# One piece of packed weights instead of two on GpSimd, seven instead of six on VectorE

### Which function is being tuned?

```python
low = W_packed & 15
high = W_packed >> 4 & 15
idx = jnp.stack([low, high], axis=-1).reshape(N, -1)
vals = NVFP4_LUT[idx]          # 0, .5, 1, 1.5, 2, 3, 4, 6 and their negatives
vals = vals.reshape(N, K // block, block) * scales[:, :, None]
...
gate = jnp.einsum('th,nh->tn', xt, Wg)
up = jnp.einsum('th,nh->tn', xt, Wu)
gelu = jnp.tanh(0.7978845608028654 * (gate + 0.044715 * gate ** 3)) * gate * 0.5 + gate * 0.5
out = jnp.einsum('tn,hn->th', gelu * up, Wd)
```

### Which lines change?

Two constants change. GpSimd decodes piece 0 alone, VectorE pieces 1 to 7. All loops over pieces, the counts of their semaphores and the addresses follow from the constants. SyncE's queue still loads piece 1 into GpSimd's second buffer, which nobody reads then.

```diff
 F1_CHUNKS, F2_CHUNKS, F3_CHUNKS = 16, 6, 17
 CH = 3 * EC * P
-POOL_PIECES, DVE_PIECES = 2, 6
+POOL_PIECES, DVE_PIECES = 1, 7
 RING = 3
```

### Where does the old version spend its time?

One profiled execution on the slowest core, in us unless ns is written; L12 is line 12 of the kernel. 1 busy time (PEld: TensorE's weight loads), 2 busy tenths in 40 slices (PEclk: granted clock), 3 DMA queues, 4 the chain that ended last, 5 costly groups with the idle time before them and its releaser, 6 DMA issues. The chain is left out here.

```text
span 2203.6 us, 27072 instructions
## 1 busy us (share of the span) xinstructions
PE 1636.9 (74%) x10018; PEld 959.6 (44%) x10018; DVE 1438.5 (65%) x3114; ACT 737.8 (33%) x1187; POOL 294.7 (13%) x365
## 2 busy tenths in 40 slices
PE   5021777599898777776796667589998868875888
PEld 3021554322254654554454445422255644553644
DVE  8997664688645665677543764678744674676643
ACT  1020331299722301341311331089922401331310
POOL 7900120000000221022000120000000230221100
PEclk9555887799999898987898887779999889987989
DMA  3024000000021101000023000000012011000012
GB/s 139 14 84 153 1 1 15 22 1 1 3 65 50 58 11 52 32 1 1 1 72 119 1 1 15 22 0 1 1 46 72 1 58 62 1 32 1 1 44 67
DMA packets 23348, 73.01 MB, mean 33 GB/s; under 512 B 2224, under 2 KB 6704, under 8 KB 21168
## 3 DMA queue, kind: packets, MB, share of 16 engines
q1 hardware_dynamic: 19152, 61.30, 8.3%
q10 hardware_dynamic: 4064, 9.96, 1.3%
HBM read 63.91 MB, written 7.34 MB: 32 GB/s over the span
## 5 line engine op out<-in xcount | busy, mean ns | idle before, releaser
L938 PE MATMUL PS<-acts,ring 128*128 128x512 f32 (+1 forms) x624 | 287.4, 606 | 4.5 <-ACT acts L1189 2.7
L1336 POOL TENSOR_TENSOR rstd<-rstd,half_neg 128x4 f32<-128x4 f32 x30 | 30.3, 1008 | 1431.8 <-DVE rstd L1423 1300.4
L780 PE MATMUL PS<-const,acts 128*128 128x128 f32 x256 | 60.2, 400 | 214.7 <-DVE acts L1425 75.8
L1189 ACT COPY acts<-PS 128x512 f32<-128x512 f32 x84 | 49.3, 587 | 466.1 <-PE PS L780 466.0
L1268 ACT ACTIVATE scratch<-PS,log 128x512 int16<-128x512 f32 x256 | 196.2, 956 | 4.5 <-PE PS L1043 4.5
L1677 DVE TENSOR_REDUCE XNM<-PS 128x1 f32<-128x1024 f32 x128 | 156.6, 1223 | 40.7 <-PE PS L1029 39.3
L1260 ACT ACTIVATE scratch<-PS,XNM 128x1024 bf16<-128x1024 f32 x128 | 175.9, 1374 | 10.0 <-DVE XNM L1677 9.7
L938 PEld LDWEIGHTS PS<-acts,ring 128*128 128x128 f32 (+1 forms) x624 | 118.9, 192 | 131.6 <-issue 121.7
L804 PE MATMUL PS<-arena,acts 128*128 128x256 f32 (+2 forms) x512 | 173.2, 498 | 2.5 <-DVE tmp L1864 2.1
L1204 ACT COPY QTX<-PS 96x1024 bf16<-96x1024 bf16 x96 | 92.2, 1011 | 211.8 <-PE PS L825 211.8
L847 PE MATMUL PS<-QTX 96*128 96x128 bf16 x1536 | 152.2, 233 | 10.4 <-DVE QTX L1485 10.4
(11 more groups left out here) (349 smaller groups left out, 3033.7 us busy)
## 6 DMA issues: line engine op xcount, KB each, us to landing
ring<-in_f SPq DMA_DIRECT2D x46, 384.0 KB, 3.0
ring<-f_weights SPq DMA_DIRECT2D x32, 384.0 KB, 3.0
f_weights<-scratch ACTq DMA_DIRECT2D x12, 384.0 KB, 2.8
QTX<-in_toeplitz SPq DMA_DIRECT2D x2, 2048.0 KB, 8.2
arena<-in_pk_l3f SPq DMA_DIRECT2D x2, 1673.0 KB, 7.4
arena<-in_pk_l2a SPq DMA_DIRECT2D x2, 1152.0 KB, 5.1
arena<-in_pk_l0f SPq DMA_DIRECT2D x2, 1056.0 KB, 8.0
arena<-in_pk_l1a SPq DMA_DIRECT2D x2, 1056.0 KB, 10.0
```

What stands on the lines that cost most here:

```text
L780: mm = pe.transpose(PS[:, g // 2, at:at + P], src(g, c), ident)
L938: mm = pe.matmul(PS[0:m, F_UP[i % 2][u]], w[:, u * E + c * P:u * E + c * P + m], src[:, c], start=c == 0, stop=c == EC - 1)
```

### How fast was the old version?

| what | value |
|---|---|
| median of 3 runs | 2201.62 us (2198.85 to 2202.39) |
| span of the profiled execution | 2203.6 us |
| TensorE busy in it | 1636.9 us, 74% |
| VectorE busy | 1438.5 us, 65% |
| ScalarE busy | 737.8 us, 33% |
| GpSimd busy | 294.7 us, 13% |
| first instruction of the first pass | 192.75 us |
| first instruction of the second pass | 1194.88 us |

### Faster or slower?

Change in run time: -1.1%.

The median fell from 2202.01 us (2198.85 to 2202.50, 4 runs) to 2177.53 us (2174.49 to 2181.99, 4 runs). The ratio is 0.9888 with a 95% interval from 0.9871 to 0.9904, so the kernel is 1.1% faster. 2176.3 us was forecast, a gain of 25.3 us; the medians show 24.5 us.

The account below looks back on a forecast made before the run. VectorE's chain, stretched by GpSimd's second piece, was taken to set the prologue's end. 33.78 us freed less 8.44 us for the added piece gave -25.34 us, from 2201.62 to 2176.3 us, range 2170 to 2183 us.

Parts of the forecast that it names:

- The releaser at the barrier: End of the prologue: VectorE's chain sets when the first pass begins; GpSimd has about 80 us to spare.
- The loss on the splits and small tables: Prologue, VectorE beside GpSimd's second piece: 32.46 us on four key splits and 1.32 us on small tables come back, 33.78 us.
- The undisturbed price of 2.49 us: Time of one VectorE key split without GpSimd beside it, taken from the later splits; high bound 2.87 us.
- The seventh piece: End of VectorE's prologue chain: one more decoded piece adds 8.44 us, undisturbed by GpSimd.
- the load's cover: ScalarE's queue: a load of scales lands 1.6 us before its piece starts, and the seventh piece's load finds the same.
- The passes: Both passes after the prologue keep their 997 and 1004 us; a change over 4 us would speak against the forecast.
- the 3.5 us allowed for the passes: Part of the range to either side: half of the 7.0 us by which the two passes differed before.
- The term put at nothing: Prologue before 67 us: GpSimd's first piece stays, and so does what it costs VectorE.
- The rival of another cause: Key splits stay long whatever GpSimd does, and the change only adds a piece: 2210.1 us, chance 3%.
- The rival of TensorE's and ScalarE's pace: Key splits wait for transposes and copy, 3.80 us each in place of 2.49 us: 2186.8 us, chance 5%.
- The rival of late loads: VectorE's pieces run out of data, five starting late by one microsecond each: 2181.3 us, chance 4%.
- The lock for a whole instruction: Port shared by VectorE and GpSimd: the first comer holds it for its whole instruction; a cast lasts 5.51 us, alone 0.29 us.

Follow-up runs that it names:

- the second profile of the changed kernel: The changed kernel run once more with nothing changed, on another chip beside the kernel with no piece on GpSimd: 2174.46 us.
- the run with three pieces: The kernel before with three pieces on GpSimd and five on VectorE: 2228.57 us, ratio 1.0116.
- the first experiment: The changed kernel with GpSimd also decoding the second piece again, which nobody stores or uses: 2210.29 us, ratio 1.0045 to the kernel before.
- the late piece: The kernel before with GpSimd's second piece waiting until VectorE has finished the values: 2202.19 us, ratio 1.0002.
- both kernels: The changed kernel with ten more VectorE reductions before the key splits, without and with GpSimd's unused second piece beside them: 2222.42 and 2223.63 us.

### Why was the prediction right?

- *The releaser at the barrier.* VectorE's chain ended the prologue before and after, and in the profile of every experiment: only ScalarE's branch comes later, by 0.2 or 0.3 us.
- *The loss on the splits and small tables*: forecast 33.78 us, measured 33.80. The undisturbed price of 2.49 us was right for all eight splits. Taking it from the splits right behind, with the same partners at work, was better than the bound of 2.87 us.
- *The seventh piece*: forecast 8.44 us, measured 8.44, without gaps, so the load's cover held.
- *The passes*: forecast unchanged, and between the two profiles within 0.4 us. That closeness is luck. In the second profile of the changed kernel pass two takes 998.27 us, 5.6 us less than before:

```profile
1169.81 0.40 SPq L719 DMA_DIRECT2D acts<-in_x  x1
...
2168.08 0.06 DVE L1457 MEMSET tmp<- 128x1 f32 x1
```

That is more than the 4 us that the prediction named as a sign against it, but the same pass differs as much among kernels that don't touch it. Over the eleven profiles here pass one takes 996.1 to 1002.1 us and pass two 997.1 to 1004.0 us. So the 7.0 us between the passes before were not a property of the second pass, and the 3.5 us allowed for the passes were too few. What sets a pass's length stays open.
- *The term put at nothing* was the first piece. It is unchanged in kind, but its price to VectorE varies: the small tables began at 67.1 us before, at 69.7 in the first profile of the changed kernel, and at 67.4 in the second. The traces show what goes with it, where the two engines first meet. In the profile before VectorE starts first, in the first profile of the changed kernel GpSimd does:

```profile
15.15 1.49 DVE L585 TENSOR_TENSOR V<-V,acts 128x1280 f32<-128x1280 f32 x1
15.60 1.74 POOL L384 TENSOR_SCALAR tmp<-ring 128x768 f32<-128x768 int32 x1 [14.66 <-DMA ring<-in_f_scales]
```

```profile
15.26 0.83 POOL L384 TENSOR_SCALAR tmp<-ring 128x768 f32<-128x768 int32 x1 [14.33 <-DMA ring<-in_f_scales]
15.36 2.07 DVE L585 TENSOR_TENSOR V<-V,acts 128x1280 f32<-128x1280 f32 x1
```

Whoever starts second takes longer. GpSimd was first here and in the run with three pieces, and the small tables began at 69.7 and 69.9 us. VectorE was first in the seven other profiles with a first piece, and they began at 67.0 to 67.5 us. No run set the order on purpose, so that it causes the 2.5 us is argued and not shown.

The two profiled executions of the changed kernel, 2180.3 and 2173.0 us long, differ by 2.3 us in the prologue and 5.6 us in pass two, less 0.5 us in pass one. That the median came within 1.2 us of the forecast is thus in part luck, while the two main terms of the sum were measured as forecast.

The rival of another cause fell with the first experiment and with the late piece: the stretch follows GpSimd's work, not the place or the transfers. The rival of TensorE's and ScalarE's pace fell with the profile after: eight splits at 2.49 us in a row. The rival of late loads fell too, since the pieces follow at 8.44 us.

The rule of the Trainium skill, Perfetto Trace Analysis, section Optimizing Scalar/DVE Operations, that a saturated VectorE may be relieved by GpSimd, held here neither for the second piece nor for the first nor for a third; its second half, that the shared port might make it useless, did. The Trainium skill, SBUF — State Buffer, section SBUF: two separate sides, holds the shared pair to be taken by VectorE's two-port modes and by its instructions with two SBUF inputs. The runs agree where they tell: sums of two SBUF operands, copies, casts and scalings were stretched, and a reduction (44.51 us in both kernels), a reciprocal and a sum with PSUM were not. That the port is the reason is the statement of the Trainium skill alone; the runs show the kinds of instructions and the times. The lock for a whole instruction, which the prediction took from the same section of the Trainium skill, fits the long instructions of the earlier trace rows but not the shorter ones in the last section below, and there the measurement decides.

### What carries over to other kernels?

An engine with 80 us to spare is no free place for work if its instructions stretch those of the engine that sets the end: look for the same instruction with two lengths, and at what runs beside the long one. Price moved work on both sides: here a piece cost VectorE 8.4 us when it did it itself and 34 us when GpSimd did it beside splits or decode. If GpSimd must have work, put it beside VectorE instructions that it doesn't hold up: beside reductions the same piece cost about 1 us (2223.63 and 2222.42 us by the medians, within the scatter of the runs).

### What did the runs show of the hardware that was not expected?

GpSimd's hold is not the same for all of its instructions. Beside those with 1536 bf16 elements in the kernel before, one VectorE instruction ended with each GpSimd one, but for the one at 86.27 us (5.38 us), beside which VectorE ended one of 4.25 us and most of the next, of 1.14 us. Beside shorter ones with 32-bit data VectorE got several through: GpSimd's second piece starts with five instructions of 768 elements, and the first split beside the last three of them took 5.23 us, twice its undisturbed time, where the next took 24.35 us. Beside the third of the five, VectorE lost time on a first instruction of 0.88 us and then ran at its own lengths:

```profile
69.04 2.79 POOL L386 TENSOR_SCALAR acts<-acts 128x768 bf16<-128x768 f32 x1
...
70.82 0.29 DVE L320 CAST KS<-scratch 128x256 bf16<-128x256 f32 x1
71.15 0.43 DVE L321 TENSOR_TENSOR res<-scratch,KS 128x256 f32<-128x256 f32 x1
```

What sets this apart was not tried.

GpSimd loses time beside VectorE as well. Its first instruction took 1.74 us behind a VectorE sum and 0.83 us in front of one, and its second piece took 48.1 us beside VectorE's decode (103.69 to 151.8 us) where it took 43.7 us beside the splits (67.21 to 110.9 us).
